# A tower of tokeniser, decayed attention and mixture of experts: loops over groups and blocks written out in full

**Profile.** One profiled execution on the slowest core, in us unless ns is written; L12 is line 12 of the kernel. 1 busy time (PEld: TensorE's weight loads), 2 busy tenths in 40 slices (PEclk: granted clock), 3 DMA queues, 4 the chain that ended last, 5 costly groups with the idle time before them and its releaser, 6 DMA issues. The chain is left out here.

```text
span 1565.1 us, 65067 instructions
## 1 busy us (share of the span) xinstructions
PE 1305.4 (83%) x24796; PEld 913.8 (58%) x24796; DVE 842.4 (54%) x3768; ACT 682.6 (44%) x1911; POOL 858.0 (55%) x1222
## 2 busy tenths in 40 slices
PE   4988988989879888888988988519988888888994
PEld 2776766767657676676766766404444444444542
DVE  2677656657556575564755777603444444444442
ACT  3444333333323343332433343106666666666662
POOL 1255445445344453543545455605777777777777
PEclk9999878778777796785978899659999999999998
DMA  2212212112111121111212221144443344434430
GB/s 65 52 51 54 52 42 51 47 38 55 38 44 46 39 55 38 48 44 37 53 39 52 47 55 35 42 148 131 130 121 114 115 123 120 117 113 122 126 104 1
DMA packets 99965, 109.72 MB, mean 70 GB/s; under 512 B 21952, under 2 KB 71783, under 8 KB 99728
## 3 DMA queue, kind: packets, MB, share of 16 engines
q1 hardware_dynamic: 79760, 88.45, 20.8%
q0 software_dynamic: 19968, 17.66, 4.4%
HBM read 67.48 MB, written 25.39 MB: 59 GB/s over the span
## 5 line engine op out<-in xcount | busy, mean ns | idle before, releaser
L572 POOL DMA_INDIRECT out<-result,rows x368 | 376.3, 1023 | 164.7 <-issue 164.4
L543 POOL DMA_INDIRECT scratch<-sent,dest x256 | 258.6, 1010 | 71.8 <-issue 67.6
L523 POOL TENSOR_TENSOR rstd<-var,minus_half 128x4 f32<-128x4 f32 x64 | 66.5, 1039 | 344.3 <-DVE var L779 344.3
L702 ACT ACTIVATE hidden<-score_ps,weights 128x512 f32<-128x512 f32 x368 | 222.9, 688 | 70.0 <-PE score_ps L1222 70.0
L1222 PE MATMUL score_ps<-x_T,weights 64*128 64x256 f32 x1472 | 185.6, 392 | 50.6 <-ACT x_T L695 50.6
L808 DVE TENSOR_TENSOR probs<-score_ps,decay_mask 128x512 f32<-128x512 f32 x256 | 158.9, 682 | 110.2 <-PE score_ps L1059 110.1
L635 ACT ACTIVATE heads_T<-score_ps 128x256 f32<-128x256 f32 x64 | 24.5, 383 | 386.8 <-PE score_ps L1157 386.8
L976 DVE TENSOR_TENSOR weighted<-front_ps,rows 128x512 f32<-128x512 f32 x92 | 63.6, 691 | 239.4 <-PE front_ps L1244 239.4
L1222 PEld LDWEIGHTS score_ps<-x_T,weights 64*128 64x128 f32 x1472 | 138.2, 188 | 82.7 <-issue 57.2
L1234 PE MATMUL qkv_ps<-hidden,weights 128*64 128x512 f32 x736 | 178.2, 605 | 0.0
L1059 PEld LDWEIGHTS score_ps<-qk_heads 8*64 8x64 f32 x8192 | 120.1, 146 | 43.9 <-issue 23.8
(11 more groups left out here) (150 smaller groups left out, 2327.1 us busy)
## 6 DMA issues: line engine op xcount, KB each, us to landing
weights<-in_bucket_weights SPq DMA_DIRECT2D x92, 388.0 KB, 3.2
xin<-in_x SPq DMA_DIRECT2D x128, 128.0 KB, 2.8
qk_heads<-qk_T SPq DMA_DIRECT2D x256, 64.0 KB
rows<-scratch SPq DMA_DIRECT2D x92, 140.0 KB, 2.1
out<-result,rows POOLq DMA_INDIRECT x368
scratch<-sent,dest POOLq DMA_INDIRECT x256
scratch<-padding_sb SPq DMA_DIRECT2D x29, 140.0 KB, 2.0
padding_sb<-in_padding SPq DMA_DIRECT2D x1, 140.0 KB, 2.3
```

Source lines behind the costliest of these rows:

```text
L523: gp.tensor_tensor(rstd[two(u)][:, :], var[:, :], minus_half[:, :], ALU.pow).then_inc(rstd_done, 1)
L543: gp.indirect_dma_start(out=scratch[:, :], out_offset=bass.IndirectOffsetOnAxis(ap=dest[two(y)][:, b:b + 1], axis=0), in_=sent[y.slot][:, ...
L572: gp.indirect_dma_start(out=out.rearrange("b t c -> (b t) c"), out_offset=bass.IndirectOffsetOnAxis(ap=ids, axis=0), in_=result[two(k)][:, ...
L702: sc.activation(hidden[two(k)][n][:, :].rearrange("p (q i t) -> p i q t", q=2, i=2), up_ps[:, 2 * (n // 2):2 * (n // 2) + 2, 2 * P * (n % ...
```

**Timings so far.**

- median of 3 runs: 1571.2 us (1568.5 to 1583.22)
- the profiled execution: 1567.18 us, span 1565.1 us
- instructions: 65067
- busy in the span: PE 83%, PEld 58%, POOL 55%, DVE 54%, ACT 44%
- granted clock, mean: 0.869
- 128 score matmuls (L1059) in one group, starting at 517.84 and 537.37 us: 1.91 us, 3.08 us
- a block in the straight steps (L1209 from 1070.39 to 1075.68) and in the loop (1102.40 to 1107.77): 5.29 us, 5.37 us
- instruction queues: 3.34 MB in 204 packets and 0.27 MB in 33

**Computes.**

```python
def tower(x):                                     # h is (8, 4096, 64)
    h = silu(xf) @ W_base.T + b_base + sigmoid(xf[..., None] * bases).reshape(...) @ W_spline.T + b_spline
    h = h + lightning_attn(layernorm(h))          # 8 heads of 8, chunks of 128 tokens, a state carried from chunk to chunk
    h = h + moe(layernorm(h))                     # 8 experts 64 -> 256 -> 64 with exact gelu, top 2 by a gate, softmax weights
    return h

def step(S, qi, ki, vi):                          # the attention of one chunk of 128
    scores = (qi @ ki.T) * mask
    out = scores @ vi + (qi * q_dec) @ S
    return blk * S + (ki * k_dec).T @ vi, out
```

**Change tried.**

`Turn` loses its loop register `i`, so every count and number is a Python integer. `groups` and `blocks` become plain Python loops over all steps (70 for the groups, 94 for the blocks) that write every step's instructions into each engine's program. The step functions stay, except for what belonged to computed counts: the `values(...)` calls, which had the engine compute a count from the loop's register, are gone, and so are the extra waits on `loaded` that stood ahead of waits on such counts. The instructions that do work, their order on each engine and all tiles are unchanged.

```diff
@@ class Turn
-    def __init__(self, i, c, per, total):
-        self.i, self.c, self.per, self.total = i, c, per, total
+    def __init__(self, c, per, total):
+        self.c, self.per, self.total = c, per, total
...
     def number(self):
-        return self.c if self.i is None else self.i * self.per + self.c
+        return self.c
...
     def count(self, each, events=None):
-        events = each if events is None else events
-        if self.i is None:
-            return each * self.c + events
-        return self.i * (self.per * each) + (each * self.c + events)
+        return each * self.c + (each if events is None else events)
...
-        def values(eng, *counts):
-            return [n if isinstance(n, int) else eng.compute_val(n) for n in counts]
...
-        def groups(eng, step):
-            lead = 3 * PER
-            loops = (GROUPS - lead) // PER - 1
-            for c in range(lead):
-                step(group(c))
-            with eng.Fori(0, loops) as i:
-                for c in range(lead, lead + PER):
-                    step(group(c, i))
-            for c in range(lead + PER * loops, GROUPS + STAGES - 1):
+        def groups(step):
+            for c in range(GROUPS + STAGES - 1):
                 step(group(c))
...
-        def blocks(eng, step):
-            lead = SLOTS
-            loops = (BLOCKS - lead) // SLOTS - 1
-            for c in range(lead):
-                step(blk(c))
-            with eng.Fori(0, loops) as i:
-                for c in range(lead, lead + SLOTS):
-                    step(blk(c, i))
-            for c in range(lead + SLOTS * loops, BLOCKS + 2):
+        def blocks(step):
+            for c in range(BLOCKS + 2):
                 step(blk(c))
...
             def store(k):
-                summed, = values(pool, k.count(1))
-                pool.wait_ge(loaded, ALL_LOADED)
-                pool.wait_ge(result_done, summed)
+                pool.wait_ge(result_done, k.count(1))
...
                 for r in range(4):
                     if r >= 2:
-                        masked, = values(pe, a.count(4, r + 1))
-                        pe.wait_ge(loaded, ALL_LOADED)
-                        pe.wait_ge(probs_done, masked)
+                        pe.wait_ge(probs_done, a.count(4, r + 1))
```

More of the change, by code:

```diff
@@ L59 @@
 class Turn:
-    def __init__(self, i, c, per, total):
-        self.i, self.c, self.per, self.total = i, c, per, total
+    def __init__(self, c, per, total):
+        self.c, self.per, self.total = c, per, total
     def back(self, n):
-        return Turn(self.i, self.c - n, self.per, self.total)
+        return Turn(self.c - n, self.per, self.total)
     def ahead(self, n):
-        return Turn(self.i, self.c + n, self.per, self.total)
+        return Turn(self.c + n, self.per, self.total)
     @property
     def exists(self):
-        assert self.i is None or self.c >= 0, "peel more steps before the loop"
-        return 0 <= self.c and (self.i is not None or self.c < self.total)
+        return 0 <= self.c < self.total
     @property
@@ L81, in number @@
     def number(self):
-        return self.c if self.i is None else self.i * self.per + self.c
+        return self.c
     @property
     def chunk(self):
-        return self.c // 2 if self.i is None else self.i * (self.per // 2) + self.c // 2
+        return self.c // 2
     def count(self, each, events=None):
-        events = each if events is None else events
-        if self.i is None:
-            return each * self.c + events
-        return self.i * (self.per * each) + (each * self.c + events)
+        return each * self.c + (each if events is None else events)
     def nth(self, slots, each):
-        if self.i is None:
-            return each * (self.c // slots + 1)
-        return self.i * (self.per // slots * each) + each * (self.c // slots + 1)
+        return each * (self.c // slots + 1)
 def build_tower(nc, x, front_w, front_scale, front_bias, wqk, wkv, wproj, bproj, slope_cols, slope_rows, slope_keys,
@@ L332, in build_tower, with group @@
         block = ctx.enter_context(nc.Block())
-        def values(eng, *counts):
-            return [n if isinstance(n, int) else eng.compute_val(n) for n in counts]
-        def group(c, i=None):
-            return Turn(i, c, PER, GROUPS)
+        def group(c):
+            return Turn(c, PER, GROUPS)
         STAGES = 7
-        def groups(eng, step):
-            lead = 3 * PER
-            loops = (GROUPS - lead) // PER - 1
-            for c in range(lead):
-                step(group(c))
-            with eng.Fori(0, loops) as i:
-                for c in range(lead, lead + PER):
-                    step(group(c, i))
-            for c in range(lead + PER * loops, GROUPS + STAGES - 1):
+        def groups(step):
+            for c in range(GROUPS + STAGES - 1):
                 step(group(c))
@@ L356, in stages, with blk @@
             return [t.back(n) for n in range(STAGES)]
-        def blk(c, i=None):
-            return Turn(i, c, SLOTS, BLOCKS)
-        def blocks(eng, step):
-            lead = SLOTS
-            loops = (BLOCKS - lead) // SLOTS - 1
-            for c in range(lead):
-                step(blk(c))
-            with eng.Fori(0, loops) as i:
-                for c in range(lead, lead + SLOTS):
-                    step(blk(c, i))
-            for c in range(lead + SLOTS * loops, BLOCKS + 2):
+        def blk(c):
+            return Turn(c, SLOTS, BLOCKS)
+        def blocks(step):
+            for c in range(BLOCKS + 2):
                 step(blk(c))
@@ L396, in load_x @@
                 if f.back(2).exists:
-                    read, = values(sp, f.back(2).count(3))
-                    sp.wait_ge(feat_done, read)
+                    sp.wait_ge(feat_done, f.back(2).count(3))
                 src = x[TILES * two(f):TILES * (two(f) + 1), :, bass.ds(f.chunk * CHUNK, CHUNK)]
@@ L404, in spread_heads @@
             def spread_heads(u):
-                copied, scored = values(sp, u.count(2), u.back(2).count(4))
                 if u.back(2).exists:
-                    sp.wait_ge(scores_ready, scored)
-                sp.wait_ge(qk_copied, copied)
+                    sp.wait_ge(scores_ready, u.back(2).count(4))
+                sp.wait_ge(qk_copied, u.count(2))
                 for r in range(4):
@@ L425, in _ @@
                 sp.dma_start(dst[:], src).then_inc(loaded, 16)
-            groups(sp, step)
+            groups(step)
             sp.dma_start(scratch[NO_BUCKET:NO_BUCKET + GT, :].rearrange("(p b) k -> p (b k)", b=TILES),
@@ L444, in load_block @@
                 if k.back(SLOTS).exists:
-                    past, = values(sp, k.back(SLOTS).nth(2, SENT))
-                    sp.wait_ge(stored[two(k)], past)
+                    sp.wait_ge(stored[two(k)], k.back(SLOTS).nth(2, SENT))
                 sp.dma_start(rows[k.slot][:, :, :].rearrange("p b k -> p (b k)"),
@@ L459, in _ @@
                 load_block(blk(c))
-            blocks(sp, block_step)
+            blocks(block_step)
             for s in range(2):
@@ L486, in find_pair @@
             def find_pair(z):
-                found, members, turned = values(pool, z.count(GATED), z.back(1).count(1), z.back(1).count(1))
-                pool.wait_ge(loaded, ALL_LOADED)
-                pool.wait_ge(gate_step, found)
+                pool.wait_ge(gate_step, z.count(GATED))
                 if z.back(1).exists:
-                    pool.wait_ge(member_done, members)
-                    pool.wait_ge(low_tanh_done, turned)
+                    pool.wait_ge(member_done, z.back(1).count(1))
+                    pool.wait_ge(low_tanh_done, z.back(1).count(1))
                 gp.tensor_scalar(low_key[:, :], low_at[:, :], float(EXPERTS - 1), None, ALU.mult).then_inc(pair_step, 1)
@@ L499, in weigh_pair @@
             def weigh_pair(z):
-                turned, = values(pool, z.count(1))
-                pool.wait_ge(loaded, ALL_LOADED)
-                pool.wait_ge(low_tanh_done, turned)
+                pool.wait_ge(low_tanh_done, z.count(1))
                 for n in range(2):
@@ L510, in number_tokens @@
                 if z.back(PER).exists:
-                    past, = values(pool, z.back(PER).nth(PER, SENT))
-                    pool.wait_ge(scattered[z.slot], past)
+                    pool.wait_ge(scattered[z.slot], z.back(PER).nth(PER, SENT))
                     gp.tensor_tensor(ids, ids, next_rows[:, :], ALU.add).then_inc(ids_done, 1)
@@ L517, in deviation @@
             def deviation(u):
-                found, used = values(pool, u.count(1), u.back(2).count(1))
-                pool.wait_ge(loaded, ALL_LOADED)
-                pool.wait_ge(var_done, found)
+                pool.wait_ge(var_done, u.count(1))
                 if u.back(2).exists:
-                    pool.wait_ge(h2_done, used)
+                    pool.wait_ge(h2_done, u.back(2).count(1))
```

(43 more changed lines are left out.)

**After the run.** The kernel now needs 6.7% less time.

| | before | after |
|---|---|---|
| median | 1569.85 us (1568.04 to 1583.22, 4 runs) | 1467.82 us (1462.27 to 1469.83, 4 runs) |
| ratio | | 0.9335, 95% interval 0.9294 to 0.9377 |
| span of the profiled execution | 1565.1 us | 1467.6 us |
| first copy of head outputs (L635; L595 after) | 44.2 us | 43.8 us |
| groups: first to last of those copies | 954.2 us | 864.6 us |

The change is faster by 6.6%. Of the 97.5 us between the two spans, 89.6 lie in the groups and 6.3 in the blocks. Each experiment's ratio is to the kernel before as it was run again beside it, with medians of 1573.5 us (1579.4 and 1573.0 beside the two experiments with pauses).

What follows compares the result with a forecast made beforehand. TensorE was taken to bound the groups and GpSimd to set the pace in the block loop. 1571 less 105 (group loop returns), less 6 (blocks), plus 5 (clock dip) gave about 1465 us, range 1440 to 1500 us.

Steps and rivals of the forecast that it cites:

- The mechanism, a stall at the return and then a group at the lower clock: At the group loop's end TensorE stands 2.9 and 1.6 us, then score matmuls take 3.08 us where they took 1.91.
- That the return is a matter of fetching code: Straight code is already fetched at the good pace in the peeled group steps, so no new price was expected.
- The term of 105 us with "no new price" for straight code: Group loop: 11 returns at 22.7 less 13.2 us, 9.5 us each, give 105 us saved; straight code brings no new price.
- The 5 us for one more dip of the clock "without a stall": A clock dip without a stall, as at 461 us, may come once more than before, costing 5 us.
- The term of 6 us in the blocks: Block loop: GpSimd's four indirect stores set 5.37 us a block, straight 5.29; 72 blocks at 0.08 us give 6 us.
- The rival, stalls by the length of TensorE's stream: TensorE's instruction stream: stalls come twice as often, 11 more at 9.5 us, about 1675 us; slower by over 1% 0.03.

**Why the prediction was right, and where its steps were off.**

The main cause, outright: every time TensorE's own program returned to the start of the group loop, TensorE stood still for about 4.5 us in two pieces (2.9 and 1.6 us), and that brought its clock from the higher to the lower of the two levels that the traces show, 1.00 and 0.50, for most of the next group. Behind the stand that ends at 528.75 us, for one, the granted clock is 0.50 from 529 to 546 us, and 1.00 again from 546.2 to 551. A turn (one group's time) took 22.7 us there, and 13.5 us elsewhere; 11 returns at 9.2 us are 101 us, of which straight code takes 11 back. The kernel before took 1569.9 us and the full change 1467.8. With the loops kept on TensorE alone, and every other engine written out, the kernel took 1556.1 us; with the loops on every engine but TensorE it took 1471.2. With 5 returns of the group loop in place of 11 it took 1509.9 us, with one return 1485.7.

- **The total.** Forecast 1465 us, in 1440 to 1500; measured 1467.8. The saving was forecast as 106 us and is 102 by the medians, 97.5 between the two profiled executions. That it came so near has some luck in it: the return was priced 0.3 us too high, a loss in straight code was left out, and 5 us set aside for something else covered part of both.
- **The mechanism, a stall at the return and then a group at the lower clock.** Right. Between the two profiles TensorE's busy time for the same matmuls fell from 1305.4 to 1234.6 us, so some 71 of 97.5 us can be put down to the clock. In a turn across a return TensorE was busy for 17.8 us and idle for 5.0, in the others busy for 12.3 and idle for 1.3. So the standing adds 3.7 us, as part of it only replaces waits for VectorE (0.5 us in a turn across a return, 0.9 in the others) and shorter stands (0.3 in the others), and the slower matmuls add 5.5. That standing still is what lowers the clock was shown without a jump: with all code straight and TensorE made to wait about 4.0 us in 11 places for a small load, the groups took 954.9 us, as much as with the loop (954.2), at a granted clock of 0.80 against 0.79. The 128 score matmuls of a group took 3.77 us behind the pause that ends at 275.04 us, at a granted clock of 0.50 (275 to 291 us), and 1.8 in most groups without a pause. No run shows what in the chip lowers the clock after a stand.
- **That the return is a matter of fetching code.** This was the ground for expecting no such price in straight code, and the profile calls the idle time only "issue". The packets of queue 8 (16 KB each) fit it, read as fetches of TensorE's code. At each of the 11 returns in the kernel before, such a packet starts within 0.6 us of the start of the first stand, and TensorE goes on 2.6 to 3.2 us after the packet's start. The second stand ends 2.3 to 2.6 us after the start of another. At the return after 524.37 us, for one, packets start at 526.16 and 529.50, and the stands, of 2.56 and 1.53 us, end at 528.75 and 531.83. A price shows only where such packets come again. A return over 8 blocks (480 matmuls and weight loads) cost nothing that shows, and in 380 us of that loop the queue had 2 packets, where straight blocks had 21 in 440 us and the loop over 24 blocks 23 in 380. Over 24 blocks (1,440) a return cost 2.3 and 5.6 us, over 4 groups (some 2,760) 9.2, and over 24 groups about 10. That a return waits for a fetch of code was not shown outright. The link is read from times that coincide; no run changed the fetching alone.
- **The term of 105 us with "no new price" for straight code.** Mis-sized. The sum took 9.5 us for a return, from 22.7 less 13.2, where the prediction's own pace of straight steps was 13.3 and the other turns of the old loop took 13.5; that makes 9.2 us and 101 in all. And the 63 turns of the written-out code take 13.7 us in the mean, which takes 11 us back. In the straight code TensorE stands 16 times between 230 and 900 us inside its rows of small matmuls, 1.05 us in the mean and up to 2.0 (before: 13 times, 0.77 us in the mean), and the granted clock there is 0.89, not the 0.93 of the first straight steps. These stands too are read as waits for code, from times alone: all 18 idle times over 0.4 us with "issue" as releaser in that stretch end 2.3 to 3.5 us after the start of a packet of queue 8, as 28 of 28 did before (2.2 to 3.3), while of the waits for VectorE of that length a third do (21 of 65 after, 13 of 41 before). Most of the 131 packets in that stretch delay nothing. The groups gave 89.6 us where 105 less 5 were forecast.
- **The 5 us for one more dip of the clock "without a stall".** Dips of a whole group did not come more often: there are two turns of 19.5 us, and there were two before away from the returns (19.0 and 19.8). None of them was without a stall. The dip named, in the turn that ends at 461 us, begins at 443.6 us (granted clock 1.00 from 441 to 443.5 us, 0.50 from 443.7 to 460), right behind a stand of 1.26 us. The other before follows a stand of 2.14 us, and the two after follow stands of 1.89 and 1.96. The lines of the kernel before:

```profile
442.15 0.38 PE L1157 MATMUL score_ps<-probs,v_pad 64*32 64x64 f32 x18 [1.26 <-issue]
...
700.36 0.58 PE L1157 MATMUL score_ps<-probs,v_pad 64*32 64x64 f32 x18 [2.14 <-issue]
```

- **The term of 6 us in the blocks.** Right in size (6.3 us) by luck, wrong in cause. The forecast had GpSimd and its stores set the pace of 5.37 us a block in the loop. With the loop on TensorE alone the blocks took 5.37 us; with the loop on GpSimd and all others but TensorE, 5.29. Nor is it the return of TensorE's loop: with iterations of 24 blocks the pace stayed at 5.37. What is left of the loop on TensorE is its computed counts. GpSimd, whose four stores of 1.02 us each (L572 on the page before) fill 4.1 us of a block, went along with the pace of TensorE.
- **The rival, stalls by the length of TensorE's stream.** By it straight code would stall twice as often and end at 1675 us, and it fell as a price that outweighs the gain. With 5 returns the groups lost 28.0 us against straight code, with 11 they lost 89.6, and straight code has stands that are fewer and shorter (16 between 230 and 900 us, 1.05 us in the mean, where the loop had 20 at its returns, 2.2 us in the mean, beside 13 others). A small part of it is true: the 11 us above.

**What to carry to other kernels.**

Look at what the busiest engine does at the ends of its loop before counting the instructions that a loop saves: a fixed idle time there, with "issue" as its releaser and as many times as the loop returns, is the price (here 2.9 and 1.6 us, ten times each in 670 us), and on TensorE the matmuls behind it show whether the clock is paid on top (here 5.5 us beside 3.7 of standing). Look too at how many packets the instruction queue whose counts follow that engine's code moves during the loop: the block loop, with 2 packets of queue 8 in 380 us, paid nothing that shows for its returns. Here the stream of the engine that paid was all that had to be written out, or its iterations made longer: TensorE's alone gave the whole gain, as far as the intervals tell (1471.2 against 1467.8 us), and iterations of 24 groups gave 1485.7. A wait put on TensorE was not paid by its length alone: 4.0 us of waiting cost 8.7 us of time in nine places of 11.

**What was not expected.**

- The clock did not answer to a pause in one way. Eleven waits of 2.0 us on straight code made turns of 13.5 to 20.0 us, 16.3 in the mean, so a pause cost between nothing and 6 us, and this was read in the shortest of four executions. Waits of 4.0 us made turns of 21.9 to 23.3 us in nine places of 11.
- Computed counts on TensorE were free in the groups, where one return and computed counts throughout gave 866.8 us against 864.6, and cost 0.08 us a block in the blocks, where TensorE waits for the copy of its transposed input once a block. In the waits of PE that wait has 35.8 us in 64 blocks with the loop (from 1140 us) and 30.3 us in 64 blocks without (from 1050 us).
- In the loop every eighth block took 5.46 us in place of 5.37, and it did so inside iterations of 24 blocks as well, without a return. This stays open.
- The instruction queues moved 3.95 MB after, which is 63.8 bytes for each of the 61,905 instructions. Before, they moved 3.61 MB for 65,067 instructions, 55.5 bytes each, so, with the packets read as fetches of code, a part of the looped code was not fetched again. That part was the other engines': queue 14 moved 0.27 MB before and 0.74 after, while queue 8, taken as TensorE's, moved 3.34 and 3.21. So TensorE's group loop, by the same reading, was fetched anew each time: queue 8 has 136 packets from 230 to 900 us before and 131 after.
- With the loops on TensorE alone the kernel was still 1.2% faster than with all loops (0.5% to 2.0% by the interval), although with TensorE written out the other engines' loops show no cost. What they cost beside TensorE's loop stays open.
